# Where the softmax denominator is applied: probabilities before the product with the values, or each head's result after it

### Which function is being tuned?

```
x = x + attn(layernorm(x)); x = x + moe(layernorm(x))
attn: q = x@Wq + bq + pe; k = x@Wk + bk + pe; v = x@Wv + bv
      p = softmax(causal(q k^T / sqrt(128)));  out = concat_h(p_h v) @ Wo
moe:  softmax(x@Wr), top 2 renormalised; sum of w * (silu(x@Wg_e) * (x@Wu_e)) @ Wd_e
```

### Which lines change?

The probabilities go to the transposes as the exponentials leave them. `attend` makes the transposed probabilities the stationary operand and `vw` the moving one, so a head's result stands in `o_bank` as tokens by features, one accumulation per query tile, and doesn't stay there: VectorE multiplies each tile by the inverse row sum and adds it to `x_all` (`accumulate`, two steps behind the scores). The bias of the values is made as a row that stands on all partitions and is added to `x_all` once per batch. `output` and `residual` are gone on all three engines.

```diff
 def transposes(b, h, qt):
-                pe.wait_ge(dve_pn, n + 1)
+                pe.wait_ge(act_p, n + 1)
...
-            def attend(b, h, first):
-                pe.wait_ge(act_pT, 32 * b + 4 * h + 3)
...
-                q3 = (QT - 1) * 128
-                for kt in range(QT - 1):
-                    pe.matmul(o_bank[:, kt * 128:q3], vw[:, kt, h * D:(h + 1) * D],
-                              pT[:, h % 2, kt, kt * 128:q3], start=(h == 0 and kt == 0),
-                              stop=False)
-                pe.wait_ge(act_pT, 32 * b + 4 * h + 4)
-                for kt in range(QT):
-                    last = pe.matmul(o_bank[:, q3:], vw[:, kt, h * D:(h + 1) * D],
-                                     pT[:, h % 2, kt, q3:], start=False,
-                                     stop=(h == H - 1 and kt == QT - 1))
-                last.then_inc(pe_av, 1)
+            def attend(b, h, q0, q1):
+                if q0 == 0:
...
+                        pe.wait_ge(dve_acc, 32 * b + 4 * h)
+                for qt in range(q0, q1):
+                    pe.wait_ge(act_pT, 32 * b + 4 * h + qt + 1)
+                    for kt in range(qt + 1):
+                        last = pe.matmul(o_bank[:, qt * D:(qt + 1) * D],
+                                         pT[:, h % 2, kt, qt * 128:(qt + 1) * 128],
+                                         vw[:, kt, h * D:(h + 1) * D], start=(kt == 0), stop=(kt == qt))
+                if q1 == QT:
+                    last.then_inc(pe_av, 1)
...
-            def residual(b, in_body):
-                pe.wait_ge(act_oT, b + 1)
...
-            def output(b):
-                act.wait_ge(pe_av, 8 * b + 8)
-                act.activation(oT[:, :], o_bank[:, :], ACT.Identity, bias=bvo[:, 0:1]).then_inc(act_oT, 1)
...
-            def normalise(b, h):
...
-                    dve.tensor_scalar(p, p, rinv[:, h % 2, qt:qt + 1], None, ALU.mult).then_inc(dve_pn, 1)
...
+            def inverse(b, h):
+                dve.wait_ge(act_p, 32 * b + 4 * h + 4)
+                dve.reciprocal(rinv[:, h % 2, :], rsum[:, h % 2, :]).then_inc(dve_rinv, 1)
...
+            def accumulate(b, h):
+                dve.wait_ge(pe_av, 8 * b + h + 1)
+                dve.wait_ge(dve_rinv, 8 * b + h + 1)
...
+                for t in range(QT):
+                    dve.scalar_tensor_tensor(out=x_tile(b, t), in0=o_bank[:, t * D:(t + 1) * D],
+                                             scalar=rinv[:, h % 2, t:t + 1], in1=x_tile(b, t),
+                                             op0=ALU.mult, op1=ALU.add).then_inc(dve_acc, 1)
...
 def body(b, first, last, odd):   # VectorE
+                    if s > 1:
+                        accumulate(b, s - 2)
+                    elif not first:
+                        accumulate(b - 1, H - 2 + s)
                     for qt in range(QT):
                         masked(b, s, qt)
...
-                    normalise(b, s)
+                    if s > 0:
+                        inverse(b, s - 1)
+                    elif not first:
+                        inverse(b - 1, H - 1)
```

More of the change, by code:

```diff
@@ L67 @@
 VW_ORDER = [(0, 0), (1, 0), (0, 1), (1, 1), (2, 0), (2, 1), (3, 1), (3, 0)]
-STEPS = 2 * H + 2 * 2 + 1 + (5 * TOPK + 1) + 4
+STEPS = 2 * 2 + (5 * TOPK + 1) + 4
 C_ID = 0
@@ L134, in block_kernel @@
         wvo_sb = [sb(f"wvo_sb{i}", [128, H * D], F32R) for i in range(2)]
-        bvo = sb("bvo", [128, 1])
+        bvo = sb("bvo", [128, D])
         wr_sb = sb("wr_sb", [128, E])
@@ L175, in block_kernel @@
         xn2T = oT
+        bv_wide = oT[:, 0:D]
         lg = sb("lg", [128, TOPK, QT * E])
@@ L268, in block_kernel @@
         dve_xn = sem("dve_xn"); dve_kT = sem("dve_kT"); dve_vw = sem("dve_vw"); dve_q = sem("dve_q")
-        dve_negs = sem("dve_negs"); dve_pn = sem("dve_pn"); dve_x2n = sem("dve_x2n")
+        dve_negs = sem("dve_negs"); dve_rinv = sem("dve_rinv"); dve_acc = sem("dve_acc"); dve_bias = sem("dve_bias"); dve_bv = sem("dve_bv"); dve_x2n = sem("dve_x2n")
         dve_oh = sem("dve_oh"); dve_gap = sem("dve_gap"); dve_slot = sem("dve_slot"); dve_lg = sem("dve_lg")
@@ L274, in block_kernel @@
         pe_q = sem("pe_q"); pe_s = sem("pe_s"); pe_t = sem("pe_t"); pe_av = sem("pe_av")
-        pe_x2 = sem("pe_x2"); pe_xn2T = sem("pe_xn2T"); pe_lg = sem("pe_lg"); pe_cnt = sem("pe_cnt")
+        pe_xn2T = sem("pe_xn2T"); pe_lg = sem("pe_lg"); pe_cnt = sem("pe_cnt")
         act_xnT = sem("act_xnT"); act_vw = sem("act_vw"); act_p = sem("act_p")
-        act_pT = sem("act_pT"); act_oT = sem("act_oT"); act_xn2T = sem("act_xn2T"); act_e2 = sem("act_e2")
+        act_pT = sem("act_pT"); act_xn2T = sem("act_xn2T"); act_e2 = sem("act_e2")
         xs_out = sem("xs_out"); rows_free = sem("rows_free"); wd_zero = sem("wd_zero")
@@ L590, in transposes, with normed @@
                 last.then_inc(pe_t, 1)
-            def attend(b, h, first):
-                pe.wait_ge(act_pT, 32 * b + 4 * h + 3)
[L594 to L598, removed]
-                        pe.wait_ge(act_bvo, 1)
-                q3 = (QT - 1) * 128
-                for kt in range(QT - 1):
-                    pe.matmul(o_bank[:, kt * 128:q3], vw[:, kt, h * D:(h + 1) * D],
-                              pT[:, h % 2, kt, kt * 128:q3], start=(h == 0 and kt == 0),
-                              stop=False)
-                pe.wait_ge(act_pT, 32 * b + 4 * h + 4)
-                for kt in range(QT):
-                    last = pe.matmul(o_bank[:, q3:], vw[:, kt, h * D:(h + 1) * D],
-                                     pT[:, h % 2, kt, q3:], start=False,
-                                     stop=(h == H - 1 and kt == QT - 1))
-                last.then_inc(pe_av, 1)
-            def residual(b, in_body):
-                pe.wait_ge(act_oT, b + 1)
+            def attend(b, h, q0, q1):
+                if q0 == 0:
+                    if h == 0:
+                        pe.wait_ge(dve_vw, 4 * b + 4)
+                    if isinstance(b, int) and b == 0 and h == 0:
+                        pe.wait_ge(act_bvo, 1)
+                    else:
+                        pe.wait_ge(dve_acc, 32 * b + 4 * h)
[7 more added lines that the diff above has]
+                    last.then_inc(pe_av, 1)
+            def normed(b, in_body):
                 if in_body:
                     pe.wait_ge(dve_vw, 4 * b + 8)
[L619 to L623, removed]
                 pe.wait_ge(dve_x2n, b + 1)
@@ L658, in value_bias @@
                 pe.wait_ge(pool_wsum, 3)
-                pe.matmul(o_bank[:, 0:1], wo_sum[:, 0:D], bkv_sb[:, 1:2],
+                pe.wait_ge(dve_bv, 1)
+                pe.matmul(o_bank[:, 0:D], bv_wide, wo_sum[:, 0:D],
                           start=True, stop=True).then_inc(pe_bvo, 1)
@@ L691, in body @@
                     if behind:
-                        attend(*prev, first or s == 0)
+                        attend(*prev, 0, QT)
                     if s == 0:
@@ L699, in body @@
                             value_bias()
-                    if not first and s == 1:
-                        residual(b - 1, True)
                     if not first and s == 3:
-                        normed(b - 1)
+                        normed(b - 1, True)
                     if s >= H - 2 and not last:
@@ L791, in expert_group @@
                     if first and i == 1:
-                        pe.wait_ge(act_oT, B)
+                        pe.wait_ge(dve_acc, 4 * H * B)
                     m_product(g, i, e[i], True)
@@ L798, in expert_group @@
                     if isinstance(g, int):
[L799 to L802, removed]
+                        if (g, i) == (0, 4):
+                            normed(B - 1, False)
                         elif (g, i) == (0, 5):
@@ L811, in _ @@
             m_transpose(0, 0)
-            attend(B - 1, H - 1, False)
+            attend(B - 1, H - 1, 0, QT)
             expert_group(0, True, False)
@@ L845, in value_bias @@
                 act.wait_ge(pe_bvo, 1)
-                act.copy(bvo[:, :], o_bank[:, 0:1]).then_inc(act_bvo, 1)
-            def output(b):
-                act.wait_ge(pe_av, 8 * b + 8)
-                act.activation(oT[:, :], o_bank[:, :], ACT.Identity, bias=bvo[:, 0:1]).then_inc(act_oT, 1)
+                act.copy(bvo[:, :], o_bank[:, 0:D]).then_inc(act_bvo, 1)
             def queries(b, h):
@@ L911, in body @@
                     if s == 0:
-                        if not first:
-                            output(b - 1)
                         for kt in range(QT):
@@ L974, in _ @@
             m_rows(0, 0)
-            output(B - 1)
             expert_group(0, True, False)
@@ L1062, in masked, with value_bias @@
                                          accum_out=nmax[:, h % 2, qt:qt + 1]).then_inc(dve_negs, 1)
-            def normalise(b, h):
[L1065 to L1071, removed]
-                    dve.tensor_scalar(p, p, rinv[:, h % 2, qt:qt + 1], None, ALU.mult).then_inc(dve_pn, 1)
[L1073 to L1086, removed]
```

(34 more changed lines are left out.)

### What did one profiled run look like?

The page is one execution under the profiler, slowest core; times in us unless marked ns, Lnnn a source line. Parts: engine busy times, 40 slices in busy tenths (PEclk is TensorE's granted clock), DMA queues, the critical chain, the costliest instruction groups (busy, mean ns, idle before and its releaser), DMA issues.

```text
span 667.2 us, 14285 instructions
## 1 busy us (share of the span) xinstructions
PE 620.2 (93%) x4107; PEld 549.5 (82%) x4108; DVE 510.6 (77%) x1703; ACT 391.8 (59%) x1127; POOL 262.2 (39%) x246
## 2 busy tenths in 40 slices
PE   8899999999989999998999999999997999999950
PEld 6688788888868888886888888888797999999940
DVE  4788788979868897986889798899688555565626
ACT  3577577757746766765676676676743444444420
POOL 4665331252153116215412621532445644444430
PEclk9899999999989999999999999999999899999995
DMA  9125100000000000000000000001013222122229
GB/s 273 59 66 140 34 1 0 5 30 1 2 26 8 0 0 32 0 0 23 12 0 0 32 0 0 29 5 33 28 46 97 73 63 63 56 63 63 64 71 335
DMA packets 34859, 30.78 MB, mean 46 GB/s; under 512 B 4880, under 2 KB 31216, under 8 KB 34800
## 3 DMA queue, kind: packets, MB, share of 16 engines
q1 hardware_dynamic: 30160, 20.51, 11.1%
q0 software_dynamic: 4352, 8.99, 4.0%
q10 hardware_dynamic: 288, 0.66, 0.3%
HBM read 17.93 MB, written 12.21 MB: 45 GB/s over the span
## 4 chain that ended last, share of the span: by engine, by line
PE 57%; issue 17%; DVE 10%; POOL 7%; DMA 4%; ACT 3%; SPq 2%; POOLq 0%; DVEq 0%
PE bank L506 10%; PE bank L510 9%; PE bank L507 9%; PE bank L774 6%; PE bank L588 6%; PE bank L604 5%; PE bank L609 5%; POOL qT L405 4%; PE bank L763 3%; DVE pr L1072 3%; POOL xs_dram L394 2%; DMA vw<-y_dram 2%; DVE pr L1059 1%; ACT pr L859 1%; PE bank L748 1%
## 5 line engine op out<-in xcount | busy, mean ns | idle before, releaser
L405 POOL TENSOR_TENSOR qT<-qT_in,qT 128x512 fp32r<-128x512 f32 x64 | 85.2, 1331 | 212.9 <-ACT qT L854 211.3
L859 ACT ACTIVATE pr<-pr,nmax 128x128 f32<-128x128 f32 (+3 forms) x256 | 142.4, 559 | 41.2 <-DVE nmax L1059 39.1
L1059 DVE CUSTOM_DVE_ANT_0 pr<-bank,cst 128x128 f32<-128x128 f32 (+3 forms) x256 | 117.2, 489 | 44.3 <-PE bank L510 36.2
L867 ACT COPY pT<-bank 128x128 f32<-128x128 f32 (+3 forms) x256 | 105.5, 423 | 77.2 <-PE bank L588 75.1
L588 PE MATMUL bank<-cst,pr 128*128 128x128 f32 x640 | 103.0, 273 | 0.9 <-ACT pT L867 0.5
L1072 DVE TENSOR_SCALAR pr<-pr,rinv 128x128 f32<-128x128 f32 (+3 forms) x256 | 101.5, 441 | 2.3
L481 POOL DMA_INDIRECT y_dram<-pr,wgu_in x72 | 69.3, 963 | 78.4 <-ACT pr L956 74.9
L604 PE MATMUL bank<-pT,vw 128*128 128x384 f32 (+2 forms) x384 | 94.8, 383 | 0.0
L604 PEld LDWEIGHTS bank<-pT,vw 128*128 128x128 f32 x384 | 71.1, 190 | 24.1
L588 PEld LDWEIGHTS bank<-cst,pr 128*128 128x128 f32 x640 | 78.6, 140 | 14.0 <-issue 3.9
L506 PE MATMUL bank<-kT,qT 128*128 128x256 f32 (+2 forms) x192 | 80.6, 420 | 1.6 <-POOL qT L405 1.1
(11 more groups left out here) (156 smaller groups left out, 1238.0 us busy)
## 6 DMA issues: line engine op xcount, KB each, us to landing
wgu_in<-xs_dram SPq DMA_DIRECT2D x72, 65.0 KB, 1.9
x_all<-L_attn_x SPq DMA_DIRECT2D x8, 256.0 KB, 5.4
pT<-y_dram SPq DMA_DIRECT2D x4, 512.0 KB, 5.2
vw<-y_dram SPq DMA_DIRECT2D x4, 512.0 KB, 8.5
out<-x_all SPq DMA_DIRECT2D x8, 256.0 KB, 6.4
wgu_in<-L_ffn_Wg SPq DMA_DIRECT2D x9, 176.0 KB, 2.3
wgu_in<-L_ffn_Wu SPq DMA_DIRECT2D x9, 176.0 KB, 2.5
wd_sb<-L_ffn_Wd SPq DMA_DIRECT2D x2, 576.0 KB, 6.8
```

Source lines behind the costliest of these rows:

```text
L405: pool.tensor_tensor(qT[1][:, h % 2, :], qT_in[:, h % 2, :], qT[0][:, h % 2, :].bitcast(F32), ALU.subtract).then_inc(pool_ql, 1)
L859: act.activation(p, p, ACT.Exp, bias=nmax[:, h % 2, qt:qt + 1], scale=-1.0, accum_out=rsum[:, h % 2, qt:qt + 1]).then_inc(act_p, 1)
L867: act.copy(pT[:, h % 2, 0:qt + 1, qt * 128:(qt + 1) * 128], t_bank[qt % 2][:, 0:(qt + 1) * 128].rearrange("p (k q) -> p k q", q=128)).then ...
L1059: dve.tensor_tensor_reduce(out=pr[:, h % 2, PR[qt]:PR[qt + 1]], in0=s_bank[qt], in1=cst[:, C_MASK + T - w:C_MASK + T], scale=-SCALE, scala ...
```

### What were the times without the change?

| what | value |
|---|---|
| median of 3 runs | 668.39 us (667.53 to 668.66) |
| profiled execution, its own time | 669.21 us |
| its span in the trace | 667.2 us |
| TensorE busy (matmuls) | 620.2 us, 93% |
| VectorE busy | 510.6 us, 77% |
| ScalarE busy | 391.8 us, 59% |
| GpSimd busy | 262.2 us, 39% |
| mean granted TensorE clock | 0.978 |

### Did it help?

The edit saved 0.82% of the run time.

The changed kernel takes 662.40 us (median of 5, 660.66 to 664.32), the kernel before beside it 667.53 us: a ratio of 0.9918, 95% interval 0.9895 to 0.9942. It is faster by 5.1 us, a third of the 14 us that were forecast. The profiled execution took 663.05 us, its span is 661.2 us. All times compared here are of executions in the same state of the chip; one slower execution of the last experiment (680.31 us) is left out.

The account below looks back on a forecast made before the run. Up to about 500 us the attention was taken as bound by TensorE, so VectorE's relief counts only by shortening TensorE's wait. Terms: 668.4 - 5 - 4 - 5 = 654; predicted 654.5 us, range 646 to 664.

Parts of the forecast that it names:

- a cheaper product with the values: TensorE, per head: 20 narrow passes at 103 ns, 2.05 us for 2.20; half of 0.15 us booked, about 5 us.
- the transposes of the sum: TensorE: these transposes go, 2.4 us for 16, of 32 in all, so about 4 us gained.
- half of TensorE's wait for the copied probabilities: TensorE ahead of the values product's last part: half its 7.4 us wait for ScalarE's copy goes, 5 us.
- the strongest way to slower: TensorE's narrow passes don't hide weight loads, 137 ns each, 0.54 us more per head: about 694 us; chance of slower 0.08.
- four accumulations for four scalings: VectorE, per head: loses four scalings, gets four accumulations at 290 ns each, 1.7 against 1.16 us.

Follow-up runs that it names:

- the last experiment: The kernel before the change with 128 warm-up matmuls of 76 columns in place of 76 of 128, 104 more instructions ahead of TensorE's loop: 669.12 us, ratio 1.0034.

### Why was the prediction wrong in its gain and right in only some of its terms?

The prediction was 654.5 us (646 to 664), 14 us less than before; measured were 662.4, 5.1 us less. The time lies in the range, the gain is a third of the one forecast. The 14 us were three terms: 5 us for a cheaper product with the values, 4 for the transposes of the sum that go, 5 for half of TensorE's wait for the copied probabilities.

- **The main cause of the shortfall is code loading at the turn of TensorE's loop, a term that the sum put at nothing.** The sum priced a step of the steady state and multiplied it by the heads. The change also made TensorE's loop of two batches longer, from 1,543 to 1,735 instructions as counted in the built programs (per head, 20 passes with 20 weight loads for 14 and 14), and moved its start. The queue that moves instructions went from 18 packets to 37 of 16,384 bytes. At both turns the loop's branch took 3.6 to 3.8 us in place of 0.2, and TensorE stood twice, 2.6 and 2.2 us at the first turn and 2.3 and 2.1 at the second, with nothing to wait for but its instructions, after which its granted clock was 0.50 for 5 us. With 40 more instructions ahead of the loop, and the loop the same, the packets were 19, the gaps gone, the branch took 0.2 us, and the kernel took 654.86 us: 7.5 us less.
- **That this lies within half a microsecond of the forecast is in part luck.** The spans of the profiled executions of the kernel before and of the one with 40 more instructions differ by 15.4 us, and 4.0 of them come from the first batch, which the forecast didn't treat apart. In the four intervals with neither the first batch nor a turn the gain is 1.0 to 1.8 us, 1.4 in the mean, where 14 us over 8 batches are 1.75. One of the three terms, the product's, was not there at all.
- The place in blocks explains the loading. Counting 256 instructions to a packet of 16,384 bytes, and taking the second wait, 17 instructions into the loop's body, as a block's end, the changed loop touches 8 blocks; the loop before, and the changed one with 40 more instructions ahead, touch 7. In the kernel before no packet of that queue is moved between 176 and 426 us, through two whole turns. The same count foretold where the kernel before would stand when 104 instructions were put ahead of its loop: 4 instructions into the body, and there it stood, for 2.6 us, at the one turn that was loaded. The Trainium skill's page "Runtime: NRT & Kernel Launch", section "Instruction fetch mechanics", states blocks of 16 KiB or 256 instructions, room for 128 KiB on TensorE, and that a taken branch out of the current window of two pages forces a fetch before execution can go on. The packets agree with the blocks (0.61 MB over 37), the gaps at the branch with the forced fetch. The window of two pages does not agree: a loop over 7 blocks was not fetched again. That 8 blocks touched did not stay, though they would fill just 128 KiB, is what the runs add.
- **The product with the values was to give 5 us and gave none.** The change makes it, per head, in 20 passes of 128 columns (a pass is one matmul of the trace); before there were 6 of 128 to 384 columns and 8 of 128. The forecast took 103 ns for each of the 20, 2.05 us per head for 2.20. The passes start every 112 ns, and the median head takes 2.23 us from the product's first pass to the next group, against 2.19 before: 0.04 us more, over 64 heads an estimated 2.5 us lost. The 103 ns were a misreading of 0.82 us for 8 passes, which held seven spacings and a short hand-over. That weights change with each pass cost nothing against the narrow passes before, which start every 112 ns too, so the strongest way to slower (137 ns a pass, 694 us) did not happen: those 137 ns were busy time, in which each group of 8 counts as 1.06 us though the next group starts after 0.82.
- **The transposes of the sum were to give 4 us**: four of them took 0.36 us from their start to the next group's (0.44 the last time), 2.9 us over 8 batches, and are gone. The 4 us were read from their busy time, 4.8 us, in which the next group already runs.
- **The wait for the copied probabilities was to halve, 5 us.** It went from 9.2 us to nothing. With 40 more instructions ahead of the loop, where no code is loaded at the turns, 4.5 us of waiting for VectorE's accumulation take its place, 1.7 and 1.8 of them at the two turns, where the wait for the copy was 2.1 and 2.0. Half was right, by another way than thought.
- **VectorE was to get four accumulations for four scalings, at 290 ns each.** They take 342 ns, 1.37 us per head for 1.16. VectorE's busy time still fell from 510.6 to 474.8 us, and in the changed kernel TensorE waits only 1.0 us in all for the accumulation. That the relief was needed is shown: with the division put back ahead of the transposes and the accumulation kept, VectorE was busy 46 of 50 us and the kernel took 687.7 us.
- Not foreseen was a gain in the first batch, 4.0 us: its interval fell from 47.59 to 43.55 us. TensorE's wait for VectorE's rest of the value weights (2.0 us) is gone, since VectorE no longer stands at the division of the first head: with the division put back, the 2.0 us are back. With it went a fall of the clock. Two stretches of the kernel before, of the same kernel with 104 more instructions ahead of its loop, and one of the changed kernel:

```profile
20.00:25.00 5.00, 3.03 (x10) 2.32 (x10) 3.47 (x5) 0.66 (x2) 4.84 (x5) 0.84 0.15 38
25.00:30.00 5.00, 5.00 (x25) 4.15 (x25) 3.10 (x15) 2.02 (x6) 0.70 (x1) 0.82 0.35 108
```

```profile
20.00:25.00 5.00, 3.08 (x13) 2.53 (x14) 3.25 (x5) 1.15 (x2) 4.84 (x5) 1.00 0.17 47
25.00:30.00 5.00, 5.00 (x32) 4.42 (x32) 4.33 (x21) 3.17 (x11) 2.13 (x3) 1.00 0.33 99
```

```profile
20.00:25.00 5.00, 4.96 (x23) 4.10 (x23) 3.23 (x6) 1.63 (x3) 4.84 (x5) 1.00 0.23 68
```

  In the kernel before TensorE did 3.03 us of work in the first stretch and was granted 0.84 and 0.82 of its clock. With 104 more instructions the same wait stands there (1.98 us), but the clock stayed at 1.00, and the interval took 45.66 us. By this comparison of single executions about 1.9 of the 4.0 us go with the fall of the clock and about 2.1 with the wait and the rest, and the wait does not always bring the fall.

### What carries over to other kernels?

Before pricing a change inside a hardware loop, count what it does to the loop's instructions on the engine that sets the time: compare the packets of the instruction queue and look for gaps with no releaser at the turn, and where they appear, move the loop's start by some instructions that cost no time or make the body shorter. Where matmuls on float32 have to be made narrower, price a pass by the spacing of starts inside a group, not by the busy time of a short group, and not by the time to the next group over the number of passes, which counts one spacing too many. When work moves between engines, look at both halves of the move: here the sum over heads fits on VectorE only because the division leaves its place ahead of the transposes.

### What did the runs show of the hardware?

- A loop of TensorE that touched 7 blocks of 16,384 bytes of code was not loaded again at its turns (18 and 19 packets in a run; in the kernel before none between 176 and 426 us); one that touched 8 was, at both turns in two kernels (37 and 38) and at one of two turns in a third, which by the count had 3 instructions in its last block (27).
- A load at the turn held TensorE for 2.1 to 2.9 us per wait. One such wait per turn stood where TensorE otherwise waited for VectorE (655.75 against 654.86 us, intervals that overlap); two in a row were followed by 5 us at a granted clock of 0.50 and cost 7.5 us over two turns.
- In float32, 128-column passes whose weights change every time start every 112 ns, in groups of 8 and of 20. The six passes of 128 to 384 columns before, 1,536 columns, took 1.38 us; twelve narrow ones of as many columns would take an estimated 12 x 112 ns = 1.34 us. Width bought next to nothing.
- VectorE's multiply and add of 128x128 out of PSUM took 342 ns in the mean with a factor per partition and 281 ns with the constant 1.0.
